# Norm, projections and causal attention as one stream of steps in a transformer layer

## The edit

Everything ahead of the feed-forward becomes one stream. The own tiles are taken in four stages of two query tiles; a step is one head of a stage against 512 keys, 256 queries wide, and 128 wide for the last keys, which only the second tile sees. Stage m takes 2m + 2 steps for each head, 320 in all (294,912 score elements a partition, before 393,216). After a start on the first eight tiles, the keys, values and queries of the following stage, the norm of its tiles, and half of the output projection in the last stage stand between the steps (`FILL`). Scores have two PSUM buffers of two banks, the context accumulators two. The normed tiles are turned by DMA transposes in place of TensorE transposes and ScalarE copies, and the own tiles are turned from the same norm, so theirs isn't computed again. The norm's statistics are made by VectorE (bn_stats) and GpSimd, the rotary sums by GpSimd. The denominators come from a 128 x 128 matrix of ones, so that the reciprocal has 128 partitions and needs no broadcast matmul. Positions are permuted on the host so that a core's own tile comes first of each four. Finished contexts of the first three stages go to DRAM and come back for the output projection. The Wq weights are loaded once for each stage. The feed-forward has other addresses and the same instructions.

```diff
--- before.py
+++ after.py
+QSTEPS = [H * (2 * m + 2) for m in range(4)]
+QFIRST = [sum(QSTEPS[:m]) for m in range(4)]
+STEPS = [(m, h, j) for m in range(4) for h in range(H) for j in range(2 * m + 2)]
+NS = len(STEPS)
+def step_of(m, h, j):
+    return QFIRST[m] + h * (2 * m + 2) + j
+def width(m, j):
+    return 256 if j < 2 * m + 1 else 128
+def kv_pieces(u):
+    return [("K", u, g) for g in range(G)] + [("V", 2 * u, 0), ("V", 2 * u + 1, 0)]
+def fill_table():
+    fill = [[] for _ in range(NS)]
+    for m in range(4):
+        n = QSTEPS[m]
+        if m < 3:
+            pieces = [p for u in range(4 * m + 4, 4 * m + 8) for p in kv_pieces(u)]
+            for i, p in enumerate(pieces):
+                fill[QFIRST[m] + i * (n - 3) // len(pieces)].append(p)
+        else:
+            for dc in range(DC):
+                fill[QFIRST[m] + 9 + 7 * dc].append(("O", dc, 0))
+        for h in range(H):
+            mq, hq = (m, h + 2) if h < H - 2 else (m + 1, h + 2 - H)
+            if mq < 4:
+                fill[QFIRST[m] + h * (2 * m + 2)].append(("Q", mq, hq))
+    assert max(len(f) for f in fill) <= 2
+    return fill
+PRO = prologue_pieces()
+FILL = fill_table()
+PIECES = PRO + [p for f in FILL for p in f]
+PLACE = {p: i for i, p in enumerate(PIECES)}
+def ln_steps():
+    stat, small, scale = {}, {}, {}
+    for u in range(5, NU):
+        s = UFIRST[u - 1]
+        stat.setdefault(s, []).append(2 * u)
+        stat.setdefault(s + 1, []).append(2 * u + 1)
+        small.setdefault(s + 2, []).append(u)
+        scale.setdefault(s + 3, []).append(2 * u)
+        scale.setdefault(s + 4, []).append(2 * u + 1)
+    return stat, small, scale
@@ host_inputs @@
+        off = tile_order(lane)
+        perm = np.concatenate([np.arange(128) + 128 * (4 * k + o) for k in range(8) for o in off])
+            x_all=np.ascontiguousarray(x[b][perm, :]),
@@ pe_program @@
+    def project(p):
+        kind, a, c = p
+        bank = bank_of(p)
+        bank_free(p)
+        if kind == "K":
+            if c == 0:
+                e.wait_ge(s["tr0"], 16 * (a + 1))
+                e.wait_ge(s["tr1"], 16 * (a + 1))
+                if a == 0:
+                    e.wait_ge(s["const"], 112)
+                    e.wait_ge(s["wk"], 16)
+            ln = b[f"lnfm{a % 2}"]
             for dc in range(DC):
-                m = e.matmul(pf(P, g % 2), b["wkb"][:, dc * GW + g * 128: dc * GW + g * 128 + 128],
-                             lnfm[:, dc * 512:(dc + 1) * 512], start=(dc == 0), stop=(dc == DC - 1))
-            m.then_inc(s["kmm"], 1)
-            e.wait_ge(s["kraw"], n + 1)
-            if n:
-                e.wait_ge(s["krope"], 3 * n - 1)
-            e.matmul(pf(P, 2), b["rot_pt_sb"][:], b[f"kraw{g % 2}"][:], start=True, stop=True).then_inc(s["krot"], 1)
-        for tl in range(4):
-            t = 4 * ch + tl
-            if t:
-                e.wait_ge(s["vevac"], t)
+                mm = e.matmul(part(P, bank, 0, 256), b["wkb"][:, dc * GW + c * 128: dc * GW + c * 128 + 128],
+                              ln[:, dc * 256:(dc + 1) * 256], start=(dc == 0), stop=(dc == DC - 1))
+            mm.then_inc(s["kmm"], 1)
...
+    def rotate(p):
+        if p[0] not in "KQ":
+            return
+        r = ROPED[p]
+        e.wait_ge(s["raw"], r + 1)
+        e.matmul(part(P, bank_of(p), 256, 512), b["rot_pt_sb"][:], b[f"raw_{r % 2}"][:], start=True, stop=True
+                 ).then_inc(s["rot"], 1)
+    def scores(k):
+        m, h, j = STEPS[k]
+        g, w = h // REP, width(m, j)
+        if k >= 2:
+            e.wait_ge(s["stt"], k - 1)
+        if j == 0:
+            e.wait_ge(s["rope"], ROPED[("Q", m, h)] + 1)
+            if h == 0:
+                e.wait_ge(s["rope"], ROPED[("K", 4 * m + 3, G - 1)] + 1)
+                if m == 0:
+                    e.wait_ge(s["vevac"], 8)
+        for i in range(4):
+            sk = 4 * j + i
+            mm = e.matmul(scores_psum(P, k)[:, i * w:(i + 1) * w], b["kfm"][:, g * T + sk * 128: g * T + sk * 128 + 128],
+                          b[f"qh{(H * m + h) % 4}"][:, 256 - w:256], start=True, stop=True)
+        mm.then_inc(s["qk"], 1)
+    def context(k):
+        m, h, j = STEPS[k]
+        g, w, hh = h // REP, width(m, j), H * m + h
+        acc = P.p5 if hh % 2 else P.p4
+        if j >= 2 * m:
+            e.wait_ge(s["mask"], 2 * hh + (j - 2 * m) + 1)
+        else:
+            e.wait_ge(s["expo"], k + 1)
+        if j == 0:
+            if hh >= 2:
+                e.wait_ge(s["ctx"], hh - 1)
+            if h == 0 and m:
+                e.wait_ge(s["vevac"], 8 * m + 8)
+        pk = b[f"p{k % 3}"]
+        for i in range(4):
+            sk = 4 * j + i
+            e.matmul(acc[:, 256 - w: 256], b["vtm"][:, sk * GW + g * 128: sk * GW + g * 128 + 128],
+                     pk[:, i * w:(i + 1) * w], start=(sk == 0), stop=False)
+        for i in range(4):
+            sk = 4 * j + i
+            mm = e.matmul(acc[:, 512 - w: 512], b["ones_sq_sb"][:], pk[:, i * w:(i + 1) * w],
+                          start=False, stop=(j == 2 * m + 1 and i == 3))
+        mm.then_inc(s["dnmm"], 1)
+    before = None
+    for p in PRO:
+        project(p)
+        if before:
+            rotate(before)
+        before = p
+    rotate(before)
+    scores(0)
+    scores(1)
+    for k in range(NS):
+        if k + 2 < NS:
+            scores(k + 2)
+        if k:
+            for p in FILL[k - 1]:
+                rotate(p)
+        for p in FILL[k]:
+            project(p)
+        context(k)
...
+    for n in range(DC):
+        dc = DC - 1 - n
+        e.wait_ge(s[f"wo{dc % 4}"], 16 * (4 + n // 4))
+        if n >= 2:
+            e.wait_ge(s["wores"], DC + n - 1)
+        for h in range(H):
+            m = e.matmul(pf(P, n % 2), b[f"wob{dc % 4}"][:, h * 128:(h + 1) * 128], ctx_b(P, h),
+                         start=(h == 0), stop=(h == H - 1))
@@ act_program @@
+    def scale(t):
+        u, i = divmod(t, 2)
+        e.wait_ge(s["lnsm"], 4 * u + 4)
         if t >= 2:
+            e.wait_ge(s[f"tr{i}"], 16 * u)
+            if t % 4 == 2:
+                e.wait_ge(s["qin"], 16 * (t // 4 + 1))
+        ls = b[f"lns{u % 2}"]
+        e.activation(out=b[f"ln{i}"][:], in_=b[f"xt{i}"][:], func=AF.Identity, scale=ls[:, i:i + 1], bias=ls[:, 2 + i:3 + i]
+                     ).then_inc(s["lnout"], 1)
...
+    for k in range(NS):
+        m, h, j = STEPS[k]
+        n = 4 * width(m, j)
+        u, p = b[f"u{k % 2}"], b[f"p{k % 3}"]
+        a = h * 8 + j - 2 * m + 6
+        e.wait_ge(s["stt"], k + 1)
+        e.activation(out=u[:, 0:n], in_=u[:, 0:n], func=AF.Tanh, scale=CS, bias=b["abias_sb"][:, a:a + 1]
+                     ).then_inc(s["tanh"], 1)
+        e.wait_ge(s["tanh"], k + 1)
+        if k >= 3:
+            e.wait_ge(s["dnmm"], k - 2)
+        e.activation(out=p[:, 0:n], in_=u[:, 0:n], func=AF.Exp, scale=SOFTCAP).then_inc(s["expo"], 1)
+        if k:
+            for q in FILL[k - 1]:
+                evacuate(q)
+        for t in LN_SCALE.get(k, []):
+            scale(t)
@@ dve_program @@
+    def statistics(t):
+        u, i = divmod(t, 2)
+        e.wait_ge(s[f"xt{i}"], 16 * (u + 1))
+        if u >= 2:
+            e.wait_ge(s["lnsm"], 4 * (u - 1))
+        for q in range(4):
+            e.bn_stats(out=b[f"bst{i}"][:, q * 6:q * 6 + 6], in_=b[f"xt{i}"][:, q * 512:(q + 1) * 512]
+                       ).then_inc(s["bnst"], 1)
+        e.wait_ge(s["bnst"], 4 * t + 4)
+        e.bn_aggr(out=b[f"mv{u % 2}"][:, 2 * i:2 * i + 2], in_=b[f"bst{i}"][:]).then_inc(s["mv"], 1)
...
+    def bias(k):
+        m, h, j = STEPS[k]
+        w = width(m, j)
+        e.wait_ge(s["qk"], k + 1)
+        if k >= 2:
+            e.wait_ge(s["expo"], k - 1)
+        e.scalar_tensor_tensor(b[f"u{k % 2}"][:, 0:4 * w].rearrange("p (i n) -> p i n", i=4),
+                               b["dq_sb"][:].rearrange("p (i n) -> p i n", i=4)[:, :, 256 - w:256], SLOPES[h],
+                               scores_psum(P, k).rearrange("p (i n) -> p i n", i=4), ALU.mult, ALU.add
+                               ).then_inc(s["stt"], 1)
+    def causal(k):
+        m, h, j = STEPS[k]
+        if j < 2 * m:
+            return
+        w = width(m, j)
+        v = b[f"p{k % 3}"][:, 0:4 * w].rearrange("p (i n) -> p i n", i=4)[:, :, 0:128]
+        e.wait_ge(s["expo"], k + 1)
+        e.tensor_tensor(v, v, b["mask_sb"][:].rearrange("p (i n) -> p i n", i=4), ALU.mult).then_inc(s["mask"], 1)
+    def head_out(k):
+        m, h, j = STEPS[k]
+        hh = H * m + h
+        acc = P.p5 if hh % 2 else P.p4
+        e.wait_ge(s["dnmm"], k + 1)
+        if hh >= 2:
+            e.wait_ge(s["ctx"], hh - 1)
+        e.reciprocal(b[f"rec{hh % 2}"][:], acc[:, 256:512]).then_inc(s["rec"], 1)
+        if m < 3:
+            if hh >= 2:
+                e.wait_ge(s[f"cst{hh % 2}"], 16 * (hh // 2))
+            cx = b[f"cst{hh % 2}"][:]
+        else:
+            if h == 0:
+                e.wait_ge(s["qmm"], 3 * H)
```

(191 more changed lines are left out.)

765 lines of the change are left out of this document (299 added, 466 removed).

## The program it belongs to

```python
x = L0_attn_hidden_states                     # (2, 4096, 2048) float32
a = layernorm(x)
q, k, v = rope(a @ Wq), rope(a @ Wk), a @ Wv  # 16, 4 and 4 heads of 128
s = (q @ k.T + alibi) / sqrt(128)             # alibi: -|t - s| * slope of the head
p = softmax(where(causal, 30 * tanh(s / 30), -inf))
x = x + (p @ v) @ Wo + bo
f = layernorm(x)
gate, up = split(f @ ternary(w_gate_up).T)
x = x + rms_norm(silu(gate) * up) @ ternary(w_proj).T
```

## Baseline

| | us |
|---|---|
| time, median of 3 runs | 4255.4 (4255.08 to 4258.25) |
| the profiled execution's span, slowest core | 4321.8 |
| spans of the eight cores in it | 4259.4 to 4321.8 |

### Profiler output for the unedited kernel

One profiled execution on the slowest core, in us unless ns is written; L12 is line 12 of the kernel. 1 busy time (PEld: TensorE's weight loads), 2 busy tenths in 40 slices (PEclk: granted clock), 3 DMA queues, 4 the chain that ended last, 5 costly groups with the idle time before them and its releaser, 6 DMA issues.

```text
span 4321.8 us, 35994 instructions; the slowest of 8 cores (4259.4 to 4321.8 us)
## 1 busy us (share of the span) xinstructions
PE 3032.1 (70%) x11840; PEld 1210.8 (28%) x11840; DVE 2553.6 (59%) x2260; ACT 2062.0 (48%) x1525; POOL 157.4 (4%) x280
## 2 busy tenths in 40 slices
PE   1554445358455556666666798999888888888888
PEld 0222222123111111111111233444344443433433
DVE  0111111023455555555555447999999999999998
ACT  3334443431444446656666423555555555544443
POOL 0000000000000000000000000000000000000000
PEclk9766666678566667677676777888999999999999
DMA  5111110144200000000000491443343334444443
GB/s 109 49 44 54 54 54 29 59 64 43 59 0 0 0 0 20 0 0 0 1 0 0 98 192 37 60 63 59 59 62 61 59 59 62 70 88 88 88 89 68
DMA packets 96135, 216.47 MB, mean 50 GB/s; under 512 B 39633, under 2 KB 48082, under 8 KB 90578
## 3 DMA queue, kind: packets, MB, share of 16 engines
q0 software_dynamic: 74304, 168.84, 22.1%
q1 hardware_dynamic: 21650, 45.33, 3.3%
HBM read 324.25 MB, written 16.78 MB: 79 GB/s over the span
## 4 chain that ended last, share of the span: by engine, by line
PE 34%; DVE 33%; ACT 18%; issue 10%; DMA 4%; DVEq 1%; ACTq 0%; POOL 0%; SPq 0%; POOLq 0%
DVE wsum L709 11%; PE pq L511 9%; ACT u L626 5%; DVE u L818 5%; PE pq L415 5%; ACT p4b L631 4%; DVE aw L728 4%; DVE aw L725 4%; PE pq L361 3%; PE pf4t L373 3%; PE pq L395 3%; DVE dsb L836 2%; PE pq L479 2%; PE pf5t L442 2%; PE pf4t L436 2%
## 5 line engine op out<-in xcount | busy, mean ns | idle before, releaser
L511 PE MATMUL pq<-ln2x,aw 128*128 128x512 bf16 x4096 | 1009.4, 404 | 105.8 <-DVE hn L892 96.8
L709 DVE TENSOR_REDUCE wsum<-raw 128x128 f32<-128x2048 bf16 x192 | 699.7, 3644 | 0.0
L646 ACT ACTIVATE raw<-raw 128x2048 bf16<-128x2048 bf16 x192 | 366.8, 1910 | 535.6 <-DVE wsum L709 530.8
L511 PEld LDWEIGHTS pq<-ln2x,aw 128*128 128x128 bf16 x4096 | 417.8, 103 | 636.1 <-issue 346.6
L626 ACT ACTIVATE u<-u,abias_sb 128x2048 f32<-128x2048 f32 x192 | 383.3, 1996 | 391.5 <-DVE u L818 391.3
L541 PE MATMUL pq<-hn,aw 128*128 128x512 bf16 x2048 | 473.8, 392 | 0.0
L415 PE MATMUL pq<-qfm,kfm 128*128 128x512 bf16 x768 | 291.7, 521 | 239.1 <-DVE u L818 205.9
L643 ACT ACTIVATE aw<-raw 128x2048 bf16<-128x2048 bf16 x192 | 366.2, 1907 | 153.7 <-PE pq L511 94.6
L818 DVE SCALAR_TENSOR_TENSOR u<-dqbb,pq 128x2048 f32<-128x2048 f32 x128 | 292.6, 2286 | 180.6 <-PE pq L415 180.6
L631 ACT ACTIVATE p4b<-u 128x2048 bf16<-128x2048 f32 x192 | 366.7, 1910 | 28.6 <-ACT u L626 0.9
L436 PE MATMUL pf4t<-p4b,vtm 128*128 128x512 bf16 x768 | 257.8, 470 | 133.2 <-DVE p4b L829 133.2
(11 more groups left out here) (121 smaller groups left out, 2630.9 us busy)
## 6 DMA issues: line engine op xcount, KB each, us to landing
raw<-wt POOLq DMA_DIRECT2D x192, 512.0 KB, 6.0
xt<-x_all POOLq DMA_DIRECT2D x32, 1024.0 KB, 5.1
wob<-wo POOLq DMA_DIRECT2D x26, 512.0 KB, 17.5
xoq<-x_own POOLq DMA_DIRECT2D x8, 1024.0 KB, 5.2
wqh<-wq POOLq DMA_DIRECT2D x16, 512.0 KB, 6.5
x<-x_ofm SPq DMA_DIRECT2D x4, 2048.0 KB, 41.9
x1s<-x SPq DMA_DIRECT2D x32, 256.0 KB, 8.3
x1l<-x1s SPq DMA_DIRECT2D x16, 512.0 KB, 3.8
```

The source lines that it names most:

```text
L511: m = e.matmul(pf(P, g % 4), chunk(P, blk, c), own(P, "ln2x", c, tc), start=(c == 0), stop=(c == DC - 1))
L646: e.activation(out=b[f"raw{k % 4}"][:], in_=b[f"raw{k % 4}"][:], func=AF.Sign).then_inc(s["wsgn"], 1)
L709: e.reduce_sum(b[f"wsum{k % 2}"][:].unsqueeze(2), b[f"raw{k % 4}"][:].rearrange("p (c j) -> p j c", c=16), axis=AX.X, apply_absolute_value ...
```

## Expected

Ahead of the feed-forward no engine is full; they take turns, with waits around one score buffer. Start 125 + stream 1,190 + output projection and norm 125 + feed-forward 1,681 gave about 3,120, set at 3,070 us (2,930 to 3,240).

## Timing with the edit

New time over old: 0.696, so faster.

The kernel after takes 2969.3 us (median of 4 runs, 2966.6 to 3046.1) for 4256.0 us before (4255.1 to 4258.3): a ratio of 0.696, with a 95% interval from 0.692 to 0.699. That is 1,287 us less. The prediction was 3,070 us, between 2,930 and 3,240.

What follows compares the result with a forecast made beforehand.

Steps and rivals of the forecast that it cites:

- TensorE, ScalarE and VectorE take turns in attention: Attention before the change: no engine is full; of 1,300 us TensorE is busy 804, ScalarE 732, VectorE 712.
- They wait for the one score buffer: Attention before: ScalarE waits 379 us for VectorE's bias step; scores wait 199 us for that step to free the buffer.
- A full step costs ScalarE 1.08 + 1.07 us, 2.3 us with its gaps: New attention stream: a step of 1024 elements is about half a batch for ScalarE, 2.3 us with gaps.
- The four stages take 180, 260, 345 and 400 us: New stream of 320 steps with projections between them: the four stages together take about 1,190 us.
- what a projection adds to it: Stream: some 130 steps also carry a projection of 2.1 to 4 us at full clock, where TensorE sets the pace.
- the clock near 0.8: Stream: TensorE's clock assumed near 0.8 for the times of the four stages.
- a wait for the exponential behind each projection: Stream steps with a projection: TensorE's sequence waits for the exponential before it goes on; TensorE may wait less than assumed.
- Transposes by DMA could hold up every projection: Slower case: DMA transposes of some 60 us each in the way of every projection, 4,300 us in all; no chance given.
- The start: Ahead of the 320 steps: weights and the first eight tiles take 125 us.
- The rest of the output projection: After the stream: half of the output projection and the second norm, about 125 of the 250 us holding both halves.
- the feed-forward: Last part of the kernel: not touched by the change, keeps its 1,681 us.

## Afterwards

### Why the prediction held, and which of its causes was wrong

The forecast was 3,070 us (2,930 to 3,240) for 4,256 us; the kernel took 2,969 us.

**The main cause.** The 1,352 us that the traces lose ahead of the feed-forward (2,612 us before, 1,260 us after) are the sum of several parts. The kernel after with all keys and values made ahead of attention stands between the two, part by part as before, and splits them. In brackets: what the same code took on a core or in an execution with a higher granted clock; these come to the 1,287 us by which the times differ, within 10 us.

| part, us | before | after, keys and values ahead | after |
|---|---|---|---|
| until the first projection | 97 | 72 | 72 |
| norm, keys and values | 709 (673) | 343 | 83, the rest in the stream |
| own tiles' norm again, and the queries | 277 (265) | in the stream | in the stream |
| attention (after: with queries and half of the output projection) | 1,354 (1,345) | 817 | 1,005 |
| rest of the output projection (before: all of it), second norm | 175 (158 to 161) | 99 | 100 |
| ahead of the feed-forward | 2,612 (2,540) | 1,331 | 1,260 |

The largest is attention: 1,354 us became 817 us, although the queries and half of the output projection went into it. The seam at the end of every head is the main cause of that. The kernel before with nothing changed but the seams (alternating context and denominator banks, denominators over 128 partitions, the next head's scores and bias ahead of the last head's output) had 904 us of attention for 1,354 in the traces, and its cores 4 to 7 took 3,793 to 3,809 us in all, some 445 us less than the kernel before. The trace of the kernel before shows 15.8 us from the last exponential of a head to the first tanh of the next, 32 times. The seams were not put back into the kernel after, so what they would cost there is not shown.

The second is the form of the norm, keys and values: 673 us became 343 us, still apart from attention. With the norm only set between the projections, in the old form, it was 542 us, so 131 of the 330 us were turns that ScalarE and TensorE took, and 199 us the new form: statistics on VectorE in place of two ScalarE passes of 1.91 us, DMA transposes in place of TensorE's and two ScalarE copies of 1.01 us a tile, the rotary sums on GpSimd. Which of these gives how much was not separated. The queries and the own tiles' second norm no longer have 265 us of their own, and the output projection has some 60 us less. The old attention with no seams and the causal cut takes 823 us; the new one, at 817 us, has the queries and half of the output projection in it as well. Whether the second score buffer or the order of the steps makes room for them is open, as neither was taken away by itself in the kernel after.

The quarter less of attention is worth some 250 us in the old loop (attention 1,354 to 1,097 us), and 124 us in the new one. These are not to be added to the seams: with both in the old kernel, the cut gave only 81 us more. The interleaving of keys and values with attention, which is what the change looks like, is small too: without it the kernel took 3,041 us, about 70 us more.

**"TensorE, ScalarE and VectorE take turns in attention": right. "They wait for the one score buffer": wrong in the main.** The prediction took 199 us in which the scores waited for the bias step to be the reason. Two score buffers alone, at the same volume, left the time at 4,232 us for 4,258 and attention at 1,324 us. ScalarE's waits for the bias step fell by 65 us there, but the batches of half the length kept it busy 70 us longer. Most of the waits for the buffer lay beside ScalarE's work: without seams the scores waited for it 216 us and the loop was still a third shorter. What the sums of waits hid was their length: ScalarE's waits for the bias step went up to 11.8 us, when a whole batch takes it 3.9 us. The sign of the seams stood in the same row as the 199 us: another 30 us in which the scores waited for the output of the head before. It was small because only the last link of the chain is put down to that name.

**Why the number held all the same.** The sum was built from what a step costs ScalarE and TensorE in the new kernel, with nothing for the end of a head. That is how the new kernel behaves (ScalarE waits 64 us in all for the bias step there), whatever the old one had lost its time to, so the wrong cause did not enter the number. The sum itself was 3,120 us, 151 us above the measured time; 50 us of this were taken off by judgement, and too long a stream was partly made up for by too short a start. That the result lies in the range is in part luck.

**"A full step costs ScalarE 1.08 + 1.07 us, 2.3 us with its gaps": right.** The trace has 1.14 and 1.06 us for the two, and in the last stage 2.26 and 2.33 us from one tanh to the next.

**"The four stages take 180, 260, 345 and 400 us": 175, 200, 250 and 380 us.** The stream was 185 us shorter than forecast. The mis-sized term is what a projection adds to it. With 2.3 us for each full step, and 0.71 + 0.63 us for each of the 64 narrow ones, the 320 steps alone take some 675 us (an estimate from the rows of the trace). The forecast left 510 us beside that, 3.4 us for each of the 150 projections in the stream; the measured 1,005 us leave 330 us, 2.2 us each. The forecast put the clock near 0.8, and a wait for the exponential behind each projection. The granted clock was 0.90 to 0.98 in the four stages, where a projection took TensorE 1.8 to 1.9 us (16 matmuls of 256 columns) or 3.6 us (of 512) at the higher of its levels. With the 72 key and value projections taken out, the stream was 188 us shorter, and TensorE had 177 us less to do in it: they cost about their own time on TensorE, and little more. The first stage met its 180 us for what looks like another reason: the DMA engines are busy 0.91 of the time there, and the landing of transposed tiles is 27% of the chain of work that ended last.

**The clock.** It was 0.67 to 0.71, by core, in attention before, and 0.95 in the stream. This is a result of the seams going, in part at least: with the seams alone gone it was 0.89 in attention. Behind the end of a head, where TensorE had had 2 us of work in 7.6 us, four matmuls of 512 columns took 1.86 us, the lower of TensorE's two levels, and 1.02 us in full run. The Trainium skill, in "TensorE: Matmul & The Clock Gate", Part 1, has the gate set by how busy the array is; the trace agrees, with those two numbers.

**"Transposes by DMA could hold up every projection": they did not.** Over the whole run TensorE waited 97 us for transposed tiles, 71 of them once, for the first tile. Of the rest, 20 us fall in the first stage. A transpose of a tile of 128 x 2048 bf16 landed after 4.4 to 29.1 us, median 9.1. The Trainium skill, in "Advanced Engine Details and Errata", DMA Advanced Topics, says that transpose DMAs are as fast as regular ones on this chip. In this trace a load of an x tile, twice the bytes, landed after a median of 6.4 us; the transposes stood behind other traffic, so this neither bears the rule out nor refutes it.

**The other parts of the sum.** The start was 155 us for 125 forecast, since the first projection waits for the first transposed tile until 71 us. The rest of the output projection took 100 us for 125, and the feed-forward 1,708 us, as before, for 1,681: the forecast had cut the stages 28 us behind the first matmul of the feed-forward, and counted these with the output projection.

### What to carry to other kernels

Sort the waits by their length before their sum: a few long ones at a boundary (a head, a tile, a chunk) can be a drain, which costs its whole chain, and here the matmul clock behind it, while many short waits can lie beside the bounding engine's work and cost little. Here alternating accumulators, and the output of one head issued behind the bias steps of the next, gave some 445 us in the old loop, where a second score buffer, with batches half as long, gave 27. A saving in volume was worth 250 us in the old loop and 81 us once its seams were gone, so savings are to be priced in the kernel that they go into. And compare like cores with like: the slowest core of the traced execution before had 36 us in one stage that other cores, with the same code and a higher granted clock, did not have.

### What the runs showed of the hardware

A reciprocal on VectorE costs by elements of a partition and not by partitions: 3.34 us for 1 x 512, 3.36 us for 128 x 512, and 1.75 us for 128 x 256, 6.5 to 6.8 ns an element, where a product of 128 x 512 took 0.69 us. So spreading the denominators over all partitions costs VectorE next to nothing, and saves the broadcast. The denominators by a matrix of ones of 128 columns took TensorE 1.03 us for four matmuls of 512 columns, as with the single column of ones (1.02 us).
